# A graph layer with normalisation on one core: two batches normalised on ScalarE, mirrored blocks copied as 32-bit words, a negative moved to GpSimd, shell 0 carried through first

## The chip, the cores and the metric

The kernel runs on one core of a Trainium2 chip. The metric is the device time of one execution in microseconds; the times given are medians of several runs. TensorE (PE) multiplies matrices, VectorE (DVE), ScalarE (ACT) and GpSimd (POOL) work elementwise, SyncE (SP) issues the transfers. Each engine takes its instructions in the order written, and semaphores are the only order between engines.

## What is computed

```python
h = maximum(layernorm(x, axis=-1), 0)            # x: 8 x 2048 x 128, float32
HW = einsum('bnf,fo->bno', h, W)                 # W: 128 x 128
A_norm = relu((A + A.T) * 0.5)                   # A: 2048 x 2048
D = sum(A_norm, axis=1)
d = where(D > 0, D ** -0.5, 0)
L = eye(N) - d[:, None] * A_norm * d[None, :]
out = x + relu(einsum('nm,bmo->bno', L, HW))
```

## The kernel before

The 2048 rows are 16 blocks of 128. The kernel builds the symmetric matrix `mat` once, in two half-precision parts (a high part times -1/2048 and a low part), and multiplies it with `g`, the normalised x with the degree factor in it, for each of the eight batches. `g` holds three pieces by block of rows: piece 0 the rounded value, piece 1 the rest, piece 2 the negative of piece 0 divided by 2048. A product group is three matmuls of 512 columns each.

**Shells.** `mat` is built in 16 shells. Shell k is row block k from the diagonal rightwards (16-k blocks) and column block k below the diagonal. For shell k: TensorE transposes the column blocks (T, four blocks at a time, L717), VectorE adds them to the row (`sums`, L422), ScalarE takes the relu and the sum of the row (`relu`, L593), GpSimd scales it into the high half (`hi_half`, L328; shell 0's on ScalarE, L632), VectorE makes the low half (`lo_half`, L446). TensorE adds up the columns (C, `column_sums`, L738), VectorE adds them to `colacc` (`add_colsums`, L431), since row block k+1 needs for its degree the columns of the shells before it. TensorE also transposes the two halves (M, `mat_transposes`, L727) and ScalarE copies the result to the mirrored place (`mirror`, L602).

**Factors.** For each shell GpSimd runs a row of small operations (`factors`): `deg` (L336) waits for the relu of its shell and for `colacc` with the shell before; then `pre3` (L340), `inv3`, a power of -1/2 (L343), and `gain2` (L346), the factor of the normalisation for batches 0 and 1. Behind it come `copy_diag` (L321), a copy of the diagonal block, `variances` (L352) and `hi_half` of the next shell. `diagonal` (VectorE, L455) waits for `copy_diag`; `diagonal_hi` (ScalarE, L608) waits for it, and `diagonal_lo` (VectorE, L477) for that; with it the shell is done (`shell_done`).

**g of batches 0 and 1.** In the shells the first two batches are normalised as well: `statistics2` (VectorE, L437, L439, L440), `normalize2` (VectorE, L464, two instructions of 128x128, into one buffer `norm2`), `g_hi2` (ScalarE: relu to half precision, L614, and the negative, L616), `g_lo2` (VectorE, L470). Batch 0's products with block k (P, L745 to L747) need `g` and shell k, and stand in TensorE's order behind the transpositions.

**The order.** Every engine has its loop over s, written out by hand. VectorE in iteration s: `normalize2(s-2)`, `add_colsums(s-2)`, `diagonal_lo(s-2)`, the first sum of shell s, `g_lo2(s-2)`, the other sums, `lo_half(s-1)`, `statistics2(s)`, `diagonal(s-1)`. ScalarE: two mirrors of s-2, `relu(s)`, two mirrors of s-2, `diagonal_hi(s-1)`, `g_hi2(s-1)`. GpSimd: `factors(s-1)`, `copy_diag(s-1)`, `variances(s)`, `hi_half(s)`. TensorE takes the list `steps`: C(s-2), then T(s) and M(s-2) in turns, then as many product groups as `PRODUCTS[s]` says. `keep_warm` (L777) issues matmuls whose result isn't used, 44 ahead of step 1 and 50 ahead of step 2. SyncE loads shells ahead, four row buffers and two column buffers deep.

Behind the shells batch 0's results are multiplied with W and stored, and batches 1 to 7 follow with 64 product groups each, with TensorE nearly without a gap.

Of the kernel before, what the change touches and what calls it, by code (L numbers as in the profile page):

```python
# [5 lines left out]
ALU = mybir.AluOpType  # L6
ACT = mybir.ActivationFunctionType
F32 = mybir.dt.float32
F16 = mybir.dt.float16

P = 128
# [9 lines left out]
def gnn_kernel(nc: bass.Bass, x: bass.AP, adj: bass.AP, W: bass.AP, out: bass.AP):  # L21
# [43 lines left out]
    with ExitStack() as ctx:  # L65
# [14 lines left out]
        norm2 = sb("norm2", [P, 2, F], F32)  # L80
# [14 lines left out]
        gain2 = sb("gain2", [P, NB, 2], F32)  # L95
        y_in = sb("y_in", [P, NB], F32)
# [51 lines left out]
        gain2_done = sem("gain2_done")  # L148
        norm2_done = sem("norm2_done")
# [28 lines left out]

        x_blocks = x.rearrange("b (t p) f -> b p t f", p=P)
# [24 lines left out]
        PRODUCTS = [0, 0, 4, 4, 4, 4, 4, 3, 4, 3, 4, 3, 4, 3, 4, 3, 4, 5, 4]  # L204
        steps, products_done = [], 0
        for s in range(len(PRODUCTS)):
            step = [("C", s - 2, 0)] if 0 <= s - 2 < NB - 1 else []
            for i in range(NCH):
                if s < NB and i < len(blocks_of(s)):
                    step.append(("T", s, i))  # L210
                if 0 <= s - 2 < NB - 1 and i < len(blocks_of(s - 1)):
# [93 lines left out]
        def _(pool):  # L305
# [25 lines left out]
            def factors(k):  # L331

                pool.wait_ge(relu_done, k + 1)
                if k >= 1:
# [12 lines left out]
                                        ).then_inc(gain2_done, 1)  # L347

# [62 lines left out]
        def _(dve):  # L411
# [46 lines left out]
            def normalize2(k):  # L458

                dve.wait_ge(gain2_done, k + 1)  # L460
                if k >= 1:
                    dve.wait_ge(glo2_done, k)
                for b in range(2):
                    nc.vector.tensor_scalar(norm2[:, b, :], xln[:, k % XLN, b, :], mv2[:, k, b, 0:1],  # L464
                                            gain2[:, k, b:b + 1], ALU.subtract, ALU.mult).then_inc(norm2_done, 1)
# [18 lines left out]
            for s in range(NB + 2):  # L484
                if s >= 2:
# [389 lines left out]
```

## Time and profile before

| | |
|---|---|
| median of three runs | 426.83 us (426.74 to 428.06) |
| span of the profiled execution | 425.0 us |
| TensorE busy | 402.6 us (95%) |
| VectorE busy | 178.6 us (42%) |
| GpSimd busy | 137.4 us (32%) |
| ScalarE busy | 132.6 us (31%) |
| granted clock of TensorE, mean | 0.998 |

Times are microseconds from the span's start. A row of the timeline has the start, the duration, the engine, the line, the operation, what it writes and reads, and in brackets how long the engine had been idle before it and what ended that. Several instructions of one line may be merged in one row (x2). Matmuls are pipelined and their ends are modelled, so TensorE's busy time overstates what it does; the shares are averages over two parts with different limits.

### The profile page before, as it was taken

The numbers are of one execution on the slowest core, as the hardware profiler recorded it, in microseconds if no ns is written. First come the engines' busy times: TensorE is split into PE (matmuls) and PEld (weight loads), VectorE is DVE, ScalarE is ACT, GpSimd is POOL, SyncE is SP. The second block draws the span as 40 slices with busy tenths as digits, with TensorE's granted clock in tenths as the row PEclk, the third lists the DMA queues.
The fourth block names the chain that finished last, engine by engine and source line by source line (L and its number), as shares of the span: only waits on it lengthen the run. The fifth ranks groups of instructions, "written<-read, shape, count | busy, mean of one in ns | idle before, by whom it ended". The sixth has DMA issues, their size and how long they took to land.

```text
span 425.0 us, 7069 instructions
## 1 busy us (share of the span) xinstructions
PE 402.6 (95%) x2678; PEld 217.5 (51%) x2678; DVE 178.6 (42%) x553; ACT 132.6 (31%) x293; POOL 137.4 (32%) x183
## 2 busy tenths in 40 slices
PE   3888999988999999999999999999999999999996
PEld 2766666543544444444444444444444444444465
DVE  1599999974104700462026400650047004800002
ACT  2467888864510311131111311041104110411121
POOL 0245788774401531045104510451035201521120
PEclk9999999999999999999999999999999999999999
DMA  7997756402750014001400121011301140010001
GB/s 243 338 312 217 206 178 158 125 19 67 183 149 2 25 51 123 2 25 50 124 1 26 49 82 41 4 48 47 99 0 30 46 123 2 25 49 26 25 26 49
DMA packets 56457, 36.07 MB, mean 85 GB/s; under 512 B 1648, under 2 KB 54384, under 8 KB 56432
## 3 DMA queue, kind: packets, MB, share of 16 engines
q1 hardware_dynamic: 56432, 35.72, 29.1%
q8 instruction: 17, 0.28, 0.3%
q14 instruction: 8, 0.07, 0.0%
HBM read 27.33 MB, written 8.39 MB: 84 GB/s over the span
## 4 chain that ended last, share of the span: by engine, by line
PE 53%; DVE 30%; POOL 7%; issue 5%; ACT 2%; DMA 1%; SPq 1%; POOLq 0%; DVEq 0%; ACTq 0%
PE acc L745 15%; PE acc L747 15%; PE acc L746 15%; DVE stage L530 7%; DVE stats L518 4%; POOL rstd L380 4%; DVE mat L446 4%; DVE norm L464 3%; DVE stage L422 3%; PE acc L845 2%; DVE stage L510 2%; DVE mv L523 2%; PE tp L752 2%; DMA stage<-in_adj_dram 1%; PE tp L753 1%
## 5 line engine op out<-in xcount | busy, mean ns | idle before, releaser
L745 PE MATMUL acc<-mat,g 128*128 128x512 f16 x496 | 188.0, 379 | 1.6 <-DVE g L470 1.6
L747 PE MATMUL acc<-mat,g 128*128 128x512 f16 x496 | 188.0, 379 | 0.0
L746 PE MATMUL acc<-mat,g 128*128 128x512 f16 x496 | 188.0, 379 | 0.0
L510 DVE SCALAR_TENSOR_TENSOR stage<-stage,acc 128x512 f16<-128x512 f16 x31 | 21.2, 686 | 189.7 <-ACT stage L646 189.7
L747 PEld LDWEIGHTS acc<-mat,g 128*128 128x128 f16 x496 | 48.5, 98 | 58.5
L745 PEld LDWEIGHTS acc<-mat,g 128*128 128x128 f16 x496 | 48.6, 98 | 54.1 <-issue 2.5
L746 PEld LDWEIGHTS acc<-mat,g 128*128 128x128 f16 x496 | 48.5, 98 | 51.3
L372 POOL TENSOR_TENSOR stage<-stage 128x512 f32<-128x512 f32 x31 | 44.9, 1450 | 86.6 <-ACT stage L655 86.6
L655 ACT ACTIVATE stage<-tp,y_out 128x128 f32<-128x128 f32 x124 | 35.2, 369 | 88.6 <-PE tp L754 84.7
L646 ACT ACTIVATE stage<-acc 128x512 f16<-128x512 f32 x31 | 18.6, 601 | 85.5 <-PE acc L747 84.4
L530 DVE TENSOR_SCALAR stage<-stage,mv,gain 128x128 f32<-128x128 f32 x96 | 30.7, 395 | 22.6 <-POOL gain L382 22.6
L378 POOL TENSOR_SCALAR veps<-mv 128x16 f32<-128x16 f32 x6 | 1.6, 264 | 116.6 <-DVE mv L523 116.6
L717 PE MATMUL tp<-ident,stage 128*128 128x128 f32 x136 | 24.4, 300 | 13.2 <-DMA stage<-in_adj_dram 7.6
L676 ACT ACTIVATE g<-stage 128x1024 f16<-128x1024 f32 x12 | 12.8, 1068 | 71.8 <-DVE stage L530 71.8
L602 ACT ACTIVATE mat<-ft 128x1024 f16<-128x1024 f16 (+3 forms) x36 | 30.0, 870 | 0.1
L422 DVE TENSOR_TENSOR stage<-stage,tp 128x512 f32<-128x512 f32 (+3 forms) x40 | 23.3, 598 | 12.9 <-PE tp L717 12.9
L752 PE MATMUL tp<-w,stage 128*128 128x128 f16 x126 | 22.9, 220 | 2.4 <-DVE stage L510 1.5
L717 PEld LDWEIGHTS tp<-ident,stage 128*128 128x128 f32 x136 | 15.5, 149 | 16.4 <-issue 6.5
L754 PE MATMUL tp<-w,stage 128*128 128x128 f16 x126 | 22.8, 219 | 0.0
L753 PE MATMUL tp<-w,stage 128*128 128x128 f16 x126 | 22.8, 219 | 0.0
L389 POOL TENSOR_SCALAR g<-g 128x1024 f16<-128x1024 f16 x12 | 12.5, 1044 | 31.3 <-DVE g L538 31.3
L727 PE MATMUL ft<-ident,mat 128*128 128x128 f16 x240 | 19.3, 219 | 0.6 <-ACT mat L602 0.6
(69 smaller groups left out, 358.6 us busy)
## 6 DMA issues: line engine op xcount, KB each, us to landing
stage<-in_x_dram SPq DMA_DIRECT2D x16, 512.0 KB, 5.1
out_dram<-stage SPq DMA_DIRECT2D x31, 256.0 KB, 2.3
stage<-in_adj_dram SPq DMA_DIRECT2D x9, 256.0 KB, 5.0
xln<-in_x_dram SPq DMA_DIRECT2D x16, 128.0 KB, 3.9
stage<-in_adj_dram SPq DMA_DIRECT2D x2, 896.0 KB, 8.1
stage<-in_adj_dram SPq DMA_DIRECT2D x2, 832.0 KB, 8.8
stage<-in_adj_dram SPq DMA_DIRECT2D x2, 768.0 KB, 8.5
stage<-in_adj_dram SPq DMA_DIRECT2D x2, 704.0 KB, 5.8
```

The lines of the kernel that those rows point to most:

```text
L372: nc.gpsimd.tensor_tensor(o, o, xs[:, par, j * BPC:(j + 1) * BPC, :], ALU.add).then_inc(add_done, 1)
L422: nc.vector.tensor_tensor(row_part(k, j, n), row_part(k, j, n), tp[:, bank, 0:n * P], ALU.add).then_inc(sum_done, 1)
L510: nc.vector.scalar_tensor_tensor(out=u16[:, j % 2, 1], in0=u16[:, j % 2, 0], scalar=U_DOWN, in1=acc[:, j, :], op0=ALU.mult, op1=ALU.subtra ...
L530: i = nc.vector.tensor_scalar(norm[:, t, :], xs[:, par, t, :], mv[:, t, 0:1], gain[:, t:t + 1], ALU.subtract, ALU.mult)
L602: nc.scalar.activation(mat[:, j:j + n, :, k * P:(k + 1) * P], ft[:, c % 2, 0:n], ACT.Copy).then_inc(matT_stored, 1)
L655: i = nc.scalar.activation(o_sb[:, j % 2, t, :], tp[:, j % 2, t * P:(t + 1) * P], ACT.Relu, scale=y_out[:, j * BPC + t:j * BPC + t + 1])
L717: t = nc.tensor.transpose(tp[:, use % 2, b * P:(b + 1) * P], src, ident[:, :])
L745: nc.tensor.matmul(acc[:, j, :], g[:, par, m, 0, :], mat[:, m, 0, cols], start=(m == 0), stop=False)
L746: nc.tensor.matmul(acc[:, j, :], g[:, par, m, 1, :], mat[:, m, 0, cols], start=False, stop=False)
L747: return nc.tensor.matmul(acc[:, j, :], g[:, par, m, 2, :], mat[:, m, 1, cols], start=False, stop=(m == NB - 1))
L752: nc.tensor.matmul(o, u16[:, slot, 0, n], w16[:, 0], start=True, stop=False)
L753: nc.tensor.matmul(o, u16[:, slot, 0, n], w16[:, 1], start=False, stop=False)
```

## The change

It does five things.

- The normalisation of batches 0 and 1 goes from VectorE to ScalarE. GpSimd works out a shift (minus mean times gain) by two more small operations in `factors`, and ScalarE applies gain and shift with the relu in one activation for each batch. `norm2` becomes two buffers; `g_hi2` copies from it, and `g_lo2` becomes a plain subtraction.
- `mirror` copies half as many elements, read as 32-bit words.
- The negative (piece 2 of g) goes from ScalarE to GpSimd, as `g_neg2`. In GpSimd's loop `g_neg2(s-2)` is the first thing of iteration s, for s of 3 and more.
- Shell 0 is carried through to its products in step 1: VectorE makes its low half, diagonal and g ahead of shell 1's sums, ScalarE its g and two mirrors ahead of `relu(1)`, and TensorE's step 1 is written out.
- The 50 `keep_warm` matmuls ahead of step 2 are dropped.

```diff
-        norm2 = sb("norm2", [P, 2, F], F32)
+        norm2 = sb("norm2", [P, 2, 2, F], F32)
+        mat_words = mat.bitcast(U32)
+        ft_words = ft.bitcast(U32)
-        PRODUCTS = [0, 0, 4, 4, 4, 4, 4, 3, 4, 3, 4, 3, 4, 3, 4, 3, 4, 5, 4]
-        steps, products_done = [], 0
+        PRODUCTS = [0, 0, 0, 4, 4, 4, 4, 3, 4, 3, 4, 3, 4, 3, 4, 3, 4, 5, 4]
+        steps, products_done = [], NCH
...
+        steps[1] = [("T", 1, 0), ("T", 1, 1), ("M", 0, 0), ("M", 0, 1), ("P", 0, 0), ("P", 0, 1),
+                    ("T", 1, 2), ("M", 0, 2), ("T", 1, 3), ("M", 0, 3), ("P", 0, 2), ("P", 0, 3), ("C", 0, 0)]
...
# GpSimd, end of factors(k)
+                pool.wait_ge(gain2_done, k + 1)
+                for b in range(2):
+                    nc.gpsimd.tensor_scalar(shift2[:, k, b:b + 1], mv2[:, k, b, 0:1], gain2[:, k, b:b + 1], -1.0,
+                                            ALU.mult, ALU.mult).then_inc(shift2_done, 1)
# GpSimd, new function and loop
+            def g_neg2(k):
+                pool.wait_ge(ghi2_done, k + 1)
+                nc.gpsimd.tensor_scalar(g[:, :, k, 2, :], g[:, :, k, 0, :], -1.0 / LO_UP, 1.0, ALU.mult, ALU.mult
+                                        ).then_inc(gneg2_done, 1)
-            for s in range(NB + 1):
-                if s >= 1:
+            for s in range(NB + 2):
+                if s >= 3:
+                    g_neg2(s - 2)
+                if 1 <= s <= NB:
                     factors(s - 1)
                     copy_diag(s - 1)
+                if s == 1:
+                    g_neg2(0)
# VectorE
-                nc.vector.scalar_tensor_tensor(out=g[:, :, k, 1, :], in0=norm2[:, :, :], scalar=0.0,
-                                               in1=g[:, :, k, 0, :], op0=ALU.max, op1=ALU.subtract
-                                               ).then_inc(glo2_done, 1)
+                nc.vector.tensor_tensor(g[:, :, k, 1, :], norm2[:, k % 2], g[:, :, k, 0, :], ALU.subtract
+                                        ).then_inc(glo2_done, 1)
-            for s in range(NB + 2):
-                if s >= 2:
-                    normalize2(s - 2)
-                    if s - 2 < NB - 1:
-                        add_colsums(s - 2)
+            sums(0)
+            statistics2(0)
+            lo_half(0)
+            diagonal(0)
+            diagonal_lo(0)
+            g_lo2(0)
+            for s in range(1, NB + 2):
+                if s >= 3:
                     diagonal_lo(s - 2)
+                if 0 <= s - 2 < NB - 1:
+                    add_colsums(s - 2)
# ScalarE
-                    nc.scalar.activation(mat[:, j:j + n, :, k * P:(k + 1) * P], ft[:, c % 2, 0:n], ACT.Copy
-                                         ).then_inc(matT_stored, 1)
+                    nc.scalar.copy(mat_words[:, j:j + n, :, k * P // 2:(k + 1) * P // 2], ft_words[:, c % 2, 0:n]
+                                   ).then_inc(matT_stored, 1)
+                act.wait_ge(shift2_done, 2 * k + 2)
+                if k >= 2:
+                    act.wait_ge(glo2_done, k - 1)
+                for b in range(2):
+                    nc.scalar.activation(norm2[:, k % 2, b, :], xln[:, k % XLN, b, :], ACT.Relu,
+                                         scale=gain2[:, k, b:b + 1], bias=shift2[:, k, b:b + 1]
+                                         ).then_inc(norm2_done, 1)
                 act.wait_ge(norm2_done, 2 * k + 2)
-                nc.scalar.activation(g[:, :, k, 0, :], norm2[:, :, :], ACT.Relu).then_inc(ghi2_done, 1)
-                act.wait_ge(ghi2_done, k + 1)
-                nc.scalar.activation(g[:, :, k, 2, :], g[:, :, k, 0, :], ACT.Copy, scale=-1.0 / LO_UP
-                                     ).then_inc(gneg2_done, 1)
+                nc.scalar.activation(g[:, :, k, 0, :], norm2[:, k % 2], ACT.Copy).then_inc(ghi2_done, 1)
...
+                if s == 1:
+                    g_hi2(0)
+                    diagonal_hi(0)
+                    mirror(0, 0)
+                    mirror(0, 1)
...
-                if s >= 1:
+                if s >= 2:
                     diagonal_hi(s - 1)
                     g_hi2(s - 1)
# TensorE, mat_transposes(k, i)
+                if i == 0:
+                    pe.wait_ge(lo_done, k + 1)
...
-                if s == 2:
-                    keep_warm(50)
```

## Rows read from the trace of the kernel before

**Rows 1.** Busy time (and instructions) of each engine by stretch, then granted clock, DMA.

```profile
62.00:81.00 19.00, 18.02 (x191) 12.03 (x189) 18.86 (x54) 15.47 (x31) 15.15 (x29) 1.00 0.57 159
81.00:103.50 22.50, 19.66 (x141) 10.08 (x139) 16.34 (x64) 13.51 (x37) 15.05 (x38) 1.00 0.11 30
```

**Rows 2.** TensorE's waits to 140 us (total, times, longest); timeline: the warming matmuls.

```profile
PE tp L717 <- DVE colacc L431: 4.0, 7, 1.1
PE acc L745 <- DVE g L470: 1.6, 2, 1.1
...
19.09 2.96 PE L777 MATMUL acc<-ident 128*128 128x128 f16 x50
```

**Rows 3.** Chain that ended last, 93 to 98 us: start, duration, engine, result.

```profile
93.27 0.31 POOL diag L321
...
93.69 0.06 DVE diag L455
...
94.51 0.15 DVE colacc L431
...
94.80 0.20 POOL deg L336
...
95.11 0.70 POOL pre L340
...
95.88 0.89 POOL inv L343
...
96.88 0.26 POOL gain L346
...
97.23 0.31 POOL diag L321
```

**Rows 4.** Timeline, ScalarE: diagonal, rounded g, and four activations with a scale by partition.

```profile
94.07 0.31 ACT L608 ACTIVATE mat<-diag 128x128 f16<-128x128 f32 x1 [1.61 <-DVE diag L455]
94.62 0.42 ACT L614 ACTIVATE g<-norm 128x256 f16<-128x256 f32 x1 [0.24 <-DVE norm L464]
...
107.42 1.13 ACT L655 ACTIVATE stage<-tp,y_out 128x128 f32<-128x128 f32 x4
```

**Rows 5.** Timeline, GpSimd: `pre3` where nothing holds it, and 256 columns.

```profile
83.33 0.31 POOL L340 TENSOR_SCALAR pre<-deg 128x1 f32<-128x1 f32 x1
...
89.74 0.41 POOL L328 TENSOR_SCALAR mat<-stage 128x256 f16<-128x256 f32 x1
```

**Rows 6.** Timeline: `gain2` beside `lo_half(5)`, then `diagonal(5)` and `diagonal(7)`.

```profile
55.21 1.48 DVE L446 SCALAR_TENSOR_TENSOR mat<-mat,stage 128x1280 f16<-128x1280 f16 x1
55.22 1.60 POOL L346 TENSOR_SCALAR gain<-inv 128x2 f32<-128x2 f32 x1
57.32 0.35 DVE L455 SCALAR_TENSOR_TENSOR diag<-ident,pre,diag 128x128 f32<-128x128 f32 x1
...
68.17 0.35 DVE L455 SCALAR_TENSOR_TENSOR diag<-ident,pre,diag 128x128 f32<-128x128 f32 x1
```

**Rows 7.** Timeline: `hi_half(9)` on GpSimd and `diagonal_lo` on VectorE beside it.

```profile
73.61 0.95 POOL L328 TENSOR_SCALAR mat<-stage 128x768 f16<-128x768 f32 x1 [0.17 <-ACT stage L593]
...
73.86 0.84 DVE L477 SCALAR_TENSOR_TENSOR mat<-mat,diag 128x128 f16<-128x128 f16 x1
```

**Rows 8.** Timeline of the start: shell 0's high half, `gain2(0)`, `lo_half(0)`, `diagonal(1)`.

```profile
14.02 1.80 ACT L632 ACTIVATE mat<-stage 128x1920 f16<-128x1920 f32 x1
...
15.77 0.26 POOL L346 TENSOR_SCALAR gain<-inv 128x2 f32<-128x2 f32 x1
...
19.88 2.15 DVE L446 SCALAR_TENSOR_TENSOR mat<-mat,stage 128x1920 f16<-128x1920 f16 x1
...
30.58 0.32 DVE L455 SCALAR_TENSOR_TENSOR diag<-ident,pre,diag 128x128 f32<-128x128 f32 x1
```

**Rows 9.** Timeline of the shells' end: `diagonal(15)`, and the last shell's first product.

```profile
101.65 0.35 DVE L455 SCALAR_TENSOR_TENSOR diag<-ident,pre,diag 128x128 f32<-128x128 f32 x1 [2.02 <-POOL diag L321]
...
103.67 0.38 PE L745 MATMUL acc<-mat,g 128*128 128x512 f16 x1 [1.05 <-DVE g L470]
```

More of the change, by code:

```diff
@@ L9 @@
 F16 = mybir.dt.float16
+U32 = mybir.dt.uint32
 P = 128
@@ L95, in gnn_kernel @@
         gain2 = sb("gain2", [P, NB, 2], F32)
+        shift2 = sb("shift2", [P, NB, 2], F32)
         y_in = sb("y_in", [P, NB], F32)
@@ L148, in gnn_kernel @@
         gain2_done = sem("gain2_done")
+        shift2_done = sem("shift2_done")
         norm2_done = sem("norm2_done")
@@ L197, in col_loads @@
             return k // COLS + (k % COLS != 0)
-        PRODUCTS = [0, 0, 4, 4, 4, 4, 4, 3, 4, 3, 4, 3, 4, 3, 4, 3, 4, 5, 4]
-        steps, products_done = [], 0
+        PRODUCTS = [0, 0, 0, 4, 4, 4, 4, 3, 4, 3, 4, 3, 4, 3, 4, 3, 4, 5, 4]
+        steps, products_done = [], NCH
         for s in range(len(PRODUCTS)):
-            step = [("C", s - 2, 0)] if 0 <= s - 2 < NB - 1 else []
+            step = [("C", s - 2, 0)] if 1 <= s - 2 < NB - 1 else []
             for i in range(NCH):
@@ L210, in gnn_kernel @@
                     step.append(("T", s, i))
-                if 0 <= s - 2 < NB - 1 and i < len(blocks_of(s - 1)):
+                if 1 <= s - 2 < NB - 1 and i < len(blocks_of(s - 1)):
                     step.append(("M", s - 2, i))
@@ L456, in diagonal @@
                                                op0=ALU.mult, op1=ALU.subtract).then_inc(diag_done, 1)
[L458 to L465, printed above, removed]
             def g_lo2(k):
                 dve.wait_ge(ghi2_done, k + 1)
-                nc.vector.scalar_tensor_tensor(out=g[:, :, k, 1, :], in0=norm2[:, :, :], scalar=0.0,
-                                               in1=g[:, :, k, 0, :], op0=ALU.max, op1=ALU.subtract
-                                               ).then_inc(glo2_done, 1)
+                nc.vector.tensor_tensor(g[:, :, k, 1, :], norm2[:, k % 2], g[:, :, k, 0, :], ALU.subtract
+                                        ).then_inc(glo2_done, 1)
             def diagonal_lo(k):
@@ L482, in _ @@
             nc.vector.tensor_copy(ident16[:, :], ident[:, :]).then_inc(ident16_done, 1)
-            for s in range(NB + 2):
-                if s >= 2:
-                    normalize2(s - 2)
-                    if s - 2 < NB - 1:
-                        add_colsums(s - 2)
+            sums(0)
[6 more added lines that the diff above has]
+                if s >= 3:
                     diagonal_lo(s - 2)
+                if 0 <= s - 2 < NB - 1:
+                    add_colsums(s - 2)
                 if s < NB:
                     sums(s, 0, 1)
-                if s >= 2:
+                if s >= 3:
                     g_lo2(s - 2)
@@ L495, in _ @@
                     sums(s, 1)
-                if 1 <= s <= NB:
+                if 2 <= s <= NB:
                     lo_half(s - 1)
@@ L499, in _ @@
                     statistics2(s)
-                if 1 <= s <= NB:
+                if 2 <= s <= NB:
                     diagonal(s - 1)
@@ L611, in g_hi2 @@
             def g_hi2(k):
+                act.wait_ge(shift2_done, 2 * k + 2)
[5 more added lines that the diff above has]
+                                         ).then_inc(norm2_done, 1)
                 act.wait_ge(norm2_done, 2 * k + 2)
-                nc.scalar.activation(g[:, :, k, 0, :], norm2[:, :, :], ACT.Relu).then_inc(ghi2_done, 1)
-                act.wait_ge(ghi2_done, k + 1)
-                nc.scalar.activation(g[:, :, k, 2, :], g[:, :, k, 0, :], ACT.Copy, scale=-1.0 / LO_UP
-                                     ).then_inc(gneg2_done, 1)
+                nc.scalar.activation(g[:, :, k, 0, :], norm2[:, k % 2], ACT.Copy).then_inc(ghi2_done, 1)
             for s in range(NB + 1):
-                if s >= 2:
+                if s == 1:
[3 more added lines that the diff above has]
+                    mirror(0, 1)
+                if s >= 3:
                     mirror(s - 2, 0)
@@ L625, in _ @@
                     relu(s)
-                if s >= 2:
+                if s == 1:
+                    mirror(0, 2)
+                    mirror(0, 3)
+                if s >= 3:
                     mirror(s - 2, 2)
```

## The prediction, made before the changed kernel ran

> **What bounds the kernel now.** I read the stretches of the trace by engine first, then what TensorE waited for, then the chain of waits, then single rounds in order of time. The kernel has two parts: the shells (to 103.5 us of the profiled run) and the batches behind them, whose length the change doesn't touch. So only the start of the last shell's products counts, at 103.67 [rows 9]. While the shells are large, VectorE is the full engine: 18.86 of 19.00 us between 62 and 81, and in the last 22.5 us of the part no engine is (VectorE 16.34, GpSimd 15.05, ScalarE 13.51) [rows 1]. TensorE waits little by name: 4.0 us for `colacc`, 1.6 us for `g`, and 50 warming matmuls take 2.96 us [rows 2]. Those three, 8.6 us, are about what could be won if nothing new appeared.
>
> The chain shows what sets a round at the end. From one `copy_diag` to the next (93.27 to 97.23) it goes: `copy_diag` on GpSimd, `diagonal` on VectorE at +0.42, the column sum at +1.24, `deg` at +1.53, `pre3`, `inv3`, `gain2`, `copy_diag` at +3.96 [rows 3]. It is a ring of dependences, not a busy engine.
>
> **Part by part.**
> (a) Two normalisations leave VectorE, two activations join ScalarE. Beside a GpSimd operation a VectorE one with such operands is drawn out: `diagonal_lo` takes 0.84 us, ending 0.14 us behind the 0.95 us `hi_half` that began before it [rows 7]. So in rounds with a long `hi_half` the freed time is not won: the next VectorE step with two inputs in SBUF (`diagonal_lo`) waits for that same `hi_half`. I take 0 there for the first half of a round; the bound on the good side is about 0.3 us a round.
> The Trainium skill ("SBUF — State Buffer", section "Who interferes with whom") has the rule for this: a VectorE instruction with two SBUF inputs and a GpSimd one that reads SBUF exclude each other for the whole instruction. The rows just named agree. By it the new `g_lo2` (a tensor_tensor with both inputs in SBUF) excludes the new GpSimd step as the old one would; were it otherwise, the ring below would be 0.35 us shorter.
>
> (b) Two shift operations on GpSimd between `gain2` and `copy_diag`. Nearest row: `gain2` itself, the same operation on two elements, 0.26 us and 0.35 us to what follows [rows 3]. For one element I take 0.30 each, 0.60 together (0.5 to 0.7). They are in the ring, for `copy_diag`, `variances` and `hi_half` are queued behind them.
>
> (c) The negative of g on GpSimd. The nearest row is 0.41 us for 128x256 [rows 5]; I count 0.45 with a gap. What counts is its place: the loop issues `g_neg2(k)` ahead of `factors(k+1)`, and it waits for `ghi2(k)`, which ScalarE writes behind `diagonal_hi(k)`, which waits for `diagonal(k)`, which waits for `copy_diag(k)`. So GpSimd now waits for its own result by way of VectorE and ScalarE, and everything queued behind it (`factors`, the diagonal, the next `hi_half`) waits too. The new ring, from `diagonal(k)`: `diagonal_hi` at +0.38 [rows 3, 4]; first normalisation +0.25 and second +0.28 (four activations of this size with a scale by partition take 1.13 us, so 0.25 apart) [rows 4]; the second lasts 0.42 (0.37 to 0.48) with 0.03 for its own semaphore; `g_hi` 0.42 [rows 4]; 1.78 so far, and 0.15 to wake GpSimd (as 94.51 plus 0.15 to `deg` at 94.80) [rows 3]: 1.93. Then `g_neg2` 0.45, `deg` to `pre3` 0.31 and `pre3` to `inv3` 0.40 (0.31 long where nothing holds it, and a gap of 0.09), `inv3` to `gain2` 1.00, `gain2` 0.35, shifts 0.60, `copy_diag` to `diagonal` 0.42 [rows 3, 5]. Sum 5.46. If `g_lo2` or `lo_half` gets in ahead of `g_neg2`, up to 0.45 is added: in the row of `pre3` at 95.11, which took 0.69 [rows 3], such a delay already shows. I take 5.75 (5.3 to 6.2) against 3.96 before.
> The Trainium skill ("ScalarE: Activation LUTs", section "What ACT_TABLE_LOAD costs") gives an activation with two pointer operands 372 ns plus 0.833 ns an element, an estimate of 0.48 us for 128 columns. No such form is in this trace; with it the ring would be 5.5 instead of 5.46.
>
> (d) Mirrors copied as words. ScalarE is busy 13.51 of 22.5 us at the end [rows 1]; it is cheaper by something between nothing and half, and hidden. If the form were as slow as before nothing changes.
>
> (e) Shell 0 first, 50 warming matmuls out. `hi` ends at 15.82 and `lo_half(0)` then starts on VectorE for 2.15 us, while `gain2(0)` ends at 16.03 [rows 8]: the two shifts stand against that operation, as `gain2` at 55.22 did, which took 1.60 us, until `lo_half` from 55.21 was over [rows 6]. So: shifts and `copy_diag` 18.05 to 19.0, normalisations and `g_hi` to 19.95, `diagonal_hi(0)` to 20.3, `diagonal_lo(0)` and `g_lo2(0)` to 21.05, and only then the sums of shell 1. On TensorE the first two product groups (6 matmuls, 1.3 us) stand ahead of shell 1's third transposition, and C(0) behind all four, near 26. With `lo_half(1)` from about 28.9 to 30.95, and gain, shifts and copy behind it, `diagonal(1)` starts at about 32.4 against 30.58 [rows 8]: +1.8 (0 to +2.5; the low end if the shifts slip in before `lo_half(0)`). The warming matmuls and TensorE's earlier products give nothing back, as TensorE is not what is late.
>
> (f) Large shells, six rounds from `diagonal(1)` at 30.58 to `diagonal(7)` at 68.17 [rows 6, 8]. Here GpSimd's `gain2` is held by `lo_half` (0.98 us and more beyond its own length) and `diagonal` comes 0.63 us after `lo_half` ends at 56.69 [rows 6]. The two shifts are added behind that: +0.6 a round, +3.6 for six (bounds +1 and +6).
> (g) Small shells, eight rounds from 68.17 to 101.65, 33.48 us in all [rows 6, 9]. At 5.75 each: 46.0, +12.5 (5.3 gives +8.9, 6.2 gives +16.1).
> (h) The end. From `diagonal(15)` at 101.65 to the products at 103.67 are 2.02 us [rows 9]. New: 1.78 to the end of `g_hi`, 0.05 to 0.45 for `g_lo2` ahead of `g_neg2`, 0.45, and 0.24 to TensorE: 2.9, +0.9 (0.5 to 1.2).
>
> **Sum** against the profiled run: 425.0 + 1.8 + 3.6 + 12.5 + 0.9 = 443.8. The median of the runs is 426.83, 1.8 above that span, so 445.6.
>
> **The rivals.**
> 1. Faster: the ring doesn't decide, because GpSimd reaches `g_neg2` with `ghi2` long written. Then VectorE's relief and the words count, and about the 8.6 us above is won less the end's 0.9: 419. For it: VectorE is full to 81. Against it: the order in the loop. It would decide if the ring were under the old 3.96, and its parts add up to more than 5. Chance 0.05.
> 2. No change: the relief in the large rounds (2 us each, if nothing of it were lost to `hi_half`) pays for the small rounds: 12 us won, 12 lost, 427. Against: the row where `diagonal_lo` is held. 0.03.
> 3. Blocking piles up: `g_lo2` and `lo_half` both get ahead of `g_neg2`, and `gain2` misses its gap in every large round: 6.2 a small round and +1.0 a large one: 425.0 + 2.5 + 6 + 16.1 + 1.2, and 1.8 for the median: 452.6. 0.17.
> 4. TensorE's clock falls in the longer gaps. It was at its upper level of 2.4 GHz (1.00) in all windows [rows 1]. A small round has about 3 us of its work, at 1.2 GHz 6 and so just over the ring: some 4 us more, 450. 0.07.
> The forecast itself, with sizes between the bounds: 0.68.
>
> **How the numbers follow.** The good bounds together (0, +1, +8.9, +0.5) give 437.2, the bad ones 452.6; cases 1 and 2 are left out with 0.08. Not all bounds fall one way, but (c) is a sum of terms none of which I have seen in this order, so I widen a little below: 435 to 453. A measurement of this kernel tells 0.3% from no change. Faster 0.05, same 0.03, slower 0.92.
>
> **What would show it.** Right: in the small shells GpSimd sits idle for `ghi2` (ScalarE's `g`) ahead of the new negative, over 1 us a round; `copy_diag` to `copy_diag` is 5.3 to 6.2 us with little dependence on the shell's size; VectorE and TensorE have clear gaps there; the chain runs GpSimd, VectorE, ScalarE, GpSimd. `diagonal(1)` starts near 32.4 and the last products near 122. Wrong: rounds under 5 us, or GpSimd idle before `deg` for `colacc` as now. The forecast falls if ScalarE's `g_hi2(k)` can be done before GpSimd finishes `hi_half(k+1)` in the small shells too.

## The result, and the profile after

The changed kernel takes 448.23 us, median of four runs (447.52 to 448.43), against 426.9 for the kernel before beside it: ratio 1.0495, 95% interval 1.0479 to 1.0511. Its profiled execution has a span of 446.6 us, 21.6 above the 425.0 of before. One execution of f1 (below) took 606.0 us at a mean granted clock of 0.66, is counted in f1's median (423.55 without it) and is left out of its ratio. Busy time by stretch, as in [rows 1]; what the columns are stands there (after the stretch and its length: TensorE, its weight loads, VectorE, ScalarE, GpSimd, then granted clock, DMA share, GB/s):

```profile
62.00:81.00 19.00, 14.41 (x160) 9.95 (x156) 13.23 (x34) 10.98 (x27) 15.12 (x31) 1.00 0.48 134
81.00:103.50 22.50, 15.93 (x142) 9.66 (x143) 13.04 (x41) 11.37 (x31) 16.24 (x36) 1.00 0.23 71
103.50:122.00 18.50, 12.20 (x57) 5.09 (x55) 6.79 (x27) 6.91 (x23) 11.44 (x32) 0.91 0.01 2
```

VectorE is relieved, 13.23 of 19 us against 18.86 (part of that is that the rounds are longer; over the whole span it is busy 170.0 us against 178.6), and nothing is faster for it: no engine is full any more, and the last shell's products start at 124.1 instead of 103.7. The waits of the changed kernel up to 126 us (who waited for whom: total, times, longest) name the new one:

```profile
DVE diag L478 <- POOL diag L330: 22.3, 14, 3.2
...
POOL g L372 <- ACT g L639: 14.8, 14, 2.1
...
PE tp L747 <- DVE colacc L454: 8.3, 8, 2.0
...
PE acc L777 <- POOL g L372: 6.8, 3, 2.6
```

GpSimd's negative waits 14.8 us for ScalarE's g, a wait that didn't exist, and VectorE's `diagonal` waits 22.3 us for GpSimd's copy. One whole round of the small shells, from `diagonal(11)` to `diagonal(12)`, in the timeline of the changed kernel (idle time ahead in brackets):

```profile
98.55 0.35 DVE L478 SCALAR_TENSOR_TENSOR diag<-ident,pre,diag 128x128 f32<-128x128 f32 x1 [2.12 <-POOL diag L330]
...
98.94 0.31 ACT L626 ACTIVATE mat<-diag 128x128 f16<-128x128 f32 x1 [3.18 <-DVE diag L478]
99.15 0.86 ACT L635 ACTIVATE norm<-xln,shift,gain 128x128 f32<-128x128 f32 x2
...
99.49 0.15 DVE L454 TENSOR_TENSOR colacc<-colacc,tp 128x4 f32<-128x4 f32 x1
...
100.05 0.42 ACT L639 ACTIVATE g<-norm 128x256 f16<-128x256 f32 x1
...
100.50 0.42 DVE L484 TENSOR_TENSOR g<-norm,g 128x256 f16<-128x256 f32 x1 [0.39 <-ACT g L639]
100.55 0.64 POOL L372 TENSOR_SCALAR g<-g 128x256 f16<-128x256 f16 x1 [1.20 <-ACT g L639]
...
100.84 0.75 DVE L469 SCALAR_TENSOR_TENSOR mat<-mat,stage 128x384 f16<-128x384 f16 x1
101.15 0.48 POOL L345 TENSOR_TENSOR deg<-rowacc,colacc 128x1 f32<-128x1 f32 x1
...
101.75 0.31 POOL L349 TENSOR_SCALAR pre<-deg 128x1 f32<-128x1 f32 x1
...
102.15 0.89 POOL L352 TENSOR_TENSOR inv<-pre,minus_half 128x3 f32<-128x3 f32 x1
103.15 0.27 POOL L355 TENSOR_SCALAR gain<-inv 128x2 f32<-128x2 f32 x1
103.51 0.50 POOL L359 TENSOR_SCALAR shift<-mv,gain 128x1 f32<-128x1 f32 x2
103.97 0.30 POOL L330 TENSOR_SCALAR diag<-stage 128x128 f32<-128x128 f32 x1
...
104.38 0.35 DVE L478 SCALAR_TENSOR_TENSOR diag<-ident,pre,diag 128x128 f32<-128x128 f32 x1 [2.12 <-POOL diag L330]
```

Read it as a ring, times from the start of `diagonal`: `diagonal`, `diagonal_hi` at +0.39, two normalisations, g until +1.92, the negative at +2.00, `deg`, `pre3`, `inv3`, `gain2`, two shifts, the copy, and the next `diagonal` at +5.83, with each engine idle while the others have the work. `colacc`, on which `deg` waited before, is complete at 99.64 and has to wait 1.5 us until GpSimd comes back to it.

By stretches, the starts of `diagonal` compared with those of before [rows 6, 8, 9] (32.39, 74.05 and 121.19 in the changed kernel):

| | before | after | difference | predicted |
|---|---|---|---|---|
| start, to `diagonal(1)` | 30.58 | 32.39 | +1.8 | +1.8 |
| six large rounds | 37.59 | 41.66 | +4.1 | +3.6 |
| eight small rounds | 33.48 | 47.14 | +13.7 | +12.5 |
| `diagonal(15)` to the first product | 2.02 | 2.89 | +0.9 | +0.9 |
| the rest | 321.3 | 322.5 | +1.2 | 0 |

The start, in the timeline of the changed kernel: `gain2(0)` slips in ahead of `lo_half(0)`, the first shift doesn't and is held until it ends.

```profile
16.23 0.27 POOL L355 TENSOR_SCALAR gain<-inv 128x2 f32<-128x2 f32 x1
16.30 2.19 DVE L469 SCALAR_TENSOR_TENSOR mat<-mat,stage 128x1920 f16<-128x1920 f16 x1 [2.37 <-ACT mat L662]
16.59 2.04 POOL L359 TENSOR_SCALAR shift<-mv,gain 128x1 f32<-128x1 f32 x1
```

And the end, from the last `diagonal` to the first product of the last shell:

```profile
121.19 0.35 DVE L478 SCALAR_TENSOR_TENSOR diag<-ident,pre,diag 128x128 f32<-128x128 f32 x1 [3.17 <-POOL diag L330]
...
123.14 0.43 DVE L484 TENSOR_TENSOR g<-norm,g 128x256 f16<-128x256 f32 x1 [0.93 <-ACT g L639]
123.19 0.64 POOL L372 TENSOR_SCALAR g<-g 128x256 f16<-128x256 f16 x1 [2.11 <-ACT g L639]
...
124.08 0.38 PE L777 MATMUL acc<-mat,g 128*128 128x512 f16 x1 [2.64 <-POOL g L372]
```

What I had put a size on only for the small shells is TensorE's clock (rival 4). The same view by stretch shows it fall behind a stretch in which TensorE had little to do (0.67 and 0.66 of 2 us):

```profile
28.00:30.00 2.00, 0.67 (x5) 0.25 (x3) 1.85 (x4) 0.62 (x1) 1.69 (x5) 1.00 1.11 367
30.00:32.00 2.00, 0.66 (x26) 0.67 (x27) 1.92 (x5) 1.17 (x2) 1.91 (x4) 1.00 0.90 290
32.00:34.00 2.00, 1.78 (x20) 1.45 (x17) 1.23 (x2) 1.19 (x4) 1.84 (x4) 0.58 1.16 324
34.00:36.00 2.00, 1.48 (x10) 1.42 (x11) 1.72 (x5) 0.78 (x2) 1.67 (x5) 0.50 0.90 315
...
124.00:126.00 2.00, 1.92 (x6) 0.83 (x7) 0.08 (x1) 0.60 (x1) 0.32 (x2) 0.62 1.15 329
```

0.50 is the level of 1.2 GHz. There the round from `diagonal(1)` to `diagonal(2)` took 8.75 us (41.14 less 32.39). The fall behind the shells' end, where TensorE is the bound, goes with the 1.2 us of the table's last line: in the profiled runs of e4 and e8 (below), where the clock falls there too, the rest takes 322.5 us; in those of e2, e3, e5 and f2, where it stays at 1.00, 321.3 as before.

### The profile page after: what moved, and what is told of

It reads as the page before. It is cut to its first block, busy times and chain, and to the rows that moved or that the text cites. A ratio compares the mean times of both kernels' runs of the same rounds, so it can differ in the third digit from the quotient of the medians.

```text
span 446.6 us, 7014 instructions
## 1 busy us (share of the span) xinstructions
PE 406.1 (91%) x2628; PEld 218.7 (49%) x2628; DVE 170.0 (38%) x521; ACT 127.9 (29%) x309; POOL 155.2 (35%) x231
## 4 chain that ended last, share of the span: by engine, by line
PE 51%; POOL 18%; DVE 17%; issue 7%; ACT 2%; DMA 1%; SPq 1%; POOLq 0%; DVEq 0%
PE acc L777 14%; PE acc L779 14%; PE acc L778 14%; DVE stage L548 7%; DVE stats L536 4%; POOL rstd L403 4%; POOL inv L352 3%; PE acc L875 2%; POOL shift L359 2%; POOL mat L337 2%; POOL g L372 2%; DVE mv L541 2%; PE tp L784 2%; POOL gain L355 2%; DMA stage<-in_adj_dram 1%
## 5 line engine op out<-in xcount | busy, mean ns | idle before, releaser
L747 PE MATMUL tp<-ident,stage 128*128 128x128 f32 x136 | 25.7, 314 | 17.5 <-DVE colacc L454 8.3
L445 DVE TENSOR_TENSOR stage<-stage,tp 128x512 f32<-128x512 f32 (+3 forms) x40 | 23.6, 600 | 11.9 <-PE tp L747 11.7
L747 PEld LDWEIGHTS tp<-ident,stage 128*128 128x128 f32 x136 | 16.5, 156 | 21.1 <-DVE colacc L454 10.1
L759 PE MATMUL ft<-ident,mat 128*128 128x128 f16 x240 | 20.7, 230 | 0.5 <-DVE mat L469 0.5
L759 PEld LDWEIGHTS ft<-ident,mat 128*128 128x128 f16 x240 | 17.7, 104 | 4.9 <-issue 0.8
```

What stands on the lines that cost most here:

```text
L445: nc.vector.tensor_tensor(row_part(k, j, n), row_part(k, j, n), tp[:, bank, 0:n * P], ALU.add).then_inc(sum_done, 1)
L747: t = nc.tensor.transpose(tp[:, use % 2, b * P:(b + 1) * P], src, ident[:, :])
L759: t = nc.tensor.transpose(ft[:, c % 2, b, h, :], mat[:, k, h, (j + b) * P:(j + b + 1) * P], ident16[:, :])
```

## The experiments

The theory: GpSimd's negative of g, issued ahead of `factors`, closes a ring over VectorE and ScalarE, and that ring's length is the small shells' round. The rivals: GpSimd simply has more work or is held by VectorE's operations; the chain over ScalarE's normalisations and the shifts costs by itself; TensorE's clock is the cause. Ratios are to the kernel before, run beside it on the same chip; there it took 428.1 us for e1 to e4, 427.0 for e5 to e8 and 427.1 for f1 to f4, so that across these groups the ratios are to be compared and not the medians. Rounds are differences of the starts of `diagonal` in the profiled runs: the six large ones go from `diagonal(1)` to `diagonal(7)`, a small one is the mean of the eight from there to `diagonal(15)`.

| kernel | median, us | ratio (interval) | six large rounds | one small round |
|---|---|---|---|---|
| before | 426.9 | 1 | 37.6 | 4.18 |
| changed | 448.23 | 1.0495 (1.0479 to 1.0511) | 41.7 | 5.89 |
| e1, negative last | 481.67 | 1.1245 (1.1223 to 1.1268) | 73.7 | 6.42 |
| e2, negative on ScalarE | 434.02 | 1.0128 (1.0104 to 1.0151) | 38.9 | 4.44 |
| e3, before with negative on GpSimd | 435.0 | 1.0172 (1.0152 to 1.0192) | 38.5 | 5.09 |
| e4, more warming | 446.38 | 1.0427 (1.041 to 1.0445) | 40.1 | 5.88 |
| e5, e2 with the old start | 429.36 | 1.006 (1.004 to 1.008) | 37.9 | 4.41 |
| e6, before with the copy first | 423.33 | 0.9912 (0.9887 to 0.9936) | 37.7 | 3.58 |
| e7, e5 with the copy first | 426.52 | 1.000 (0.9985 to 1.0015) | 36.7 | 4.09 |
| e8, changed with the old start | 444.9 | 1.0415 (1.0389 to 1.0441) | 40.3 | 5.89 |
| f1, e6 with warming | 423.57 | 0.9922 (0.9909 to 0.9934) | 37.7 | 3.58 |
| f2, changed with the copy first | 442.74 | 1.0384 (1.0364 to 1.0404) | 38.7 | 5.33 |
| f3, negative behind the copy | 457.23 | 1.0712 (1.0697 to 1.0728) | 54.5 | 5.42 |
| f4, f1 with words | 422.95 | 0.9907 (0.9893 to 0.9921) | 37.4 | 3.59 |

**e1: the negative as the last thing of an iteration.**

```diff
             for s in range(NB + 2):
-                if s >= 3:
-                    g_neg2(s - 2)
                 if 1 <= s <= NB:
...
                         hi_half(s)
+                if s >= 3:
+                    g_neg2(s - 2)
```

> The changed kernel with one thing moved: the negative of g on GpSimd is the last thing of iteration s instead of the first, so that factors, diagonal copy, variances and hi_half aren't queued behind ScalarE's g any more. Theory (a ring through copy_diag, diagonal, diagonal_hi, g_hi, negative, factors): the small shells fall from 5.9 us a round to about 4.45 (deg to copy_diag 2.54 as now, diagonal +0.42, column sum +0.94, and GpSimd's own hi_half and negative in between), 8 rounds save 11.5 us, the large ones 1 to 3: 433 to 437. Rival (GpSimd has too much work, or is held by VectorE's operations with two inputs, wherever the negative stands): 445 to 449.

Both forecasts missed: 481.67. The six large rounds became 73.7 us instead of 41.7. GpSimd's and TensorE's rows around 95 us in its timeline:

```profile
91.39 0.19 POOL L345 TENSOR_TENSOR deg<-rowacc,colacc 128x1 f32<-128x1 f32 x1 [7.02 <-DVE colacc L454]
...
95.81 1.05 POOL L337 TENSOR_SCALAR mat<-stage 128x1024 f16<-128x1024 f32 x1
96.82 0.40 POOL L372 TENSOR_SCALAR g<-g 128x256 f16<-128x256 f16 x1
...
97.48 0.59 PE L777 MATMUL acc<-mat,g 128*128 128x512 f16 x1 [4.49 <-POOL g L372]
...
102.22 0.19 POOL L345 TENSOR_TENSOR deg<-rowacc,colacc 128x1 f32<-128x1 f32 x1 [5.00 <-DVE colacc L454]
```

Now GpSimd idles 5 to 7 us for `colacc`: the products of step s wait for the negative, the negative stands behind `hi_half(s)`, the column sums stand behind the products on TensorE, and the degree of the next shell needs the column sums. I had moved a step off one ring and onto a longer one, by way of an engine I hadn't followed. TensorE's clock was down there as well (0.67 to 0.84 between 40 and 120 us); what share of the time is the clock's was not separated. From step 13 on TensorE is over a shell behind with its products (by `PRODUCTS` no step from there on has a product of shell s-2), so the new ring can't close, and there the round was as expected: the last three small rounds took 4.47, 4.47 and 4.17 us (the forecast was 4.45), against 5.71, 5.56 and 5.54 in the changed kernel, with the same operations on every engine.

**e2: the negative back on ScalarE, behind g.**

```diff
-                if s >= 3:
-                    g_neg2(s - 2)
...
-                if s == 1:
-                    g_neg2(0)
...
                 nc.scalar.activation(g[:, :, k, 0, :], norm2[:, k % 2], ACT.Copy).then_inc(ghi2_done, 1)
+                act.wait_ge(ghi2_done, k + 1)
+                nc.scalar.activation(g[:, :, k, 2, :], g[:, :, k, 0, :], ACT.Copy, scale=-1.0 / LO_UP
+                                     ).then_inc(gneg2_done, 1)
```

> The changed kernel with the negative of g back on ScalarE behind g_hi, all else as changed (shifts, normalisation on ScalarE, words, shell 0 first). Theory: the ring is gone with it; a small round is the column-sum ring of before plus the two shifts, 4.2 to 4.6 us against 4.2 before: 432 to 436, so the rest of the change together costs 5 to 9 us over the kernel before. Rival (it is the longer chain by ScalarE's two normalisations and the shifts that costs): 442 or more.

434.02, and a small round is 4.44 us: as the theory had it. The shifts and ScalarE's normalisations are still there, so they aren't what made 5.9 out of 4.2. `diagonal(1)` started at 34.67 here, TensorE's clock having fallen at 22 us, and it fell once more at 32.

**e3: the kernel before with the negative on GpSimd, ahead of `factors`.**

```diff
+            for s in range(NB + 2):
+                if s >= 2:
+                    g_neg2(s - 2)
+                if 1 <= s <= NB:
                     factors(s - 1)
                     copy_diag(s - 1)
...
-                nc.scalar.activation(g[:, :, k, 2, :], g[:, :, k, 0, :], ACT.Copy, scale=-1.0 / LO_UP
-                                     ).then_inc(gneg2_done, 1)
```

> The kernel before with one part of the change: the negative of g on GpSimd as the first thing of iteration s. Theory: the ring closes here too, but shorter, by VectorE's norms: diagonal to g_hi's end 1.35, negative to 2.1, then deg to copy_diag 2.0 and 0.42: 4.6 to 4.9 us a small round against 4.2, 0 to 0.3 in the large ones, 0.5 at the end: 430 to 434. Rival (the place of the negative is harmless without the rest): 426 to 428.

435.0, 1 us above the range (by the ratio to the kernel before, 0.2 above it): this one part, alone, costs 1.72%. The direction is the theory's; a small round took 5.09 us on average instead of 4.6 to 4.9. The last four, 4.82, 4.80, 4.53 and 4.67, lie in the range or just under it; the excess is in the first four, 5.84, 5.50, 5.50 and 5.07. There GpSimd, late by the negative, comes to `inv3` or `pre3` when `lo_half` has just begun: `inv3` takes 1.66 us instead of 0.89 in the round from 68.84 to 74.68.

```profile
71.98 1.08 DVE L454 SCALAR_TENSOR_TENSOR mat<-mat,stage 128x896 f16<-128x896 f16 x1
72.14 1.66 POOL L343 TENSOR_TENSOR inv<-pre,minus_half 128x3 f32<-128x3 f32 x1
```

**e4: 45 warming transpositions at the start of step 3.**

```diff
                     keep_warm(44)
+                if s == 3:
+                    pe.wait_ge(matT_stored, f_before[1])
+                    for _ in range(45):
+                        nc.tensor.transpose(ft[:, 0, 0, 0, :], ident16[:, :], ident16[:, :])
```

> The changed kernel with 45 warming transpositions into the unused ft bank at the start of step 3, where TensorE sat idle from 28.6 to 31 us and its granted clock then was 0.50 to 0.58 from 32 to 38 us. Theory: the clock stays at 1.00 there; diagonal(2) comes 0.5 to 1.5 us earlier and the kernel takes 446.7 to 447.8 (the small rounds stay at 5.9). Rival (the clock's fall is what made the change slower): under 440. Other rival: no change, 448.2, as TensorE isn't what is late.

446.38, a little under the range: 1.9 us less than the changed kernel by the medians, 2.9 by the ratios. The small rounds stay at 5.88, so the clock isn't what makes them long. In the profiled run the round from `diagonal(1)` to `diagonal(2)` fell from 8.75 to 7.14 us with the clock at 1.00 there, but the clock fell earlier (0.70 between 20 and 24 us) and `diagonal(1)` came at 33.96, so the span was about the same, 446.5. That execution was the slowest of the four, 448.28 against 446.12 to 446.42, so the profile doesn't show what the others won. How much warming alone would give stays open; by these numbers it is 2 to 3 us of the 21.

**e5: e2 with the start of before.** Steps, VectorE's and ScalarE's order for shell 0 and the 50 warming matmuls as before; what is left of the change are the two normalisations on ScalarE with the shifts, and the words.

```diff
-        PRODUCTS = [0, 0, 0, 4, 4, 4, 4, 3, 4, 3, 4, 3, 4, 3, 4, 3, 4, 5, 4]
-        steps, products_done = [], NCH
+        PRODUCTS = [0, 0, 4, 4, 4, 4, 4, 3, 4, 3, 4, 3, 4, 3, 4, 3, 4, 5, 4]
+        steps, products_done = [], 0
...
-        steps[1] = [("T", 1, 0), ("T", 1, 1), ("M", 0, 0), ("M", 0, 1), ("P", 0, 0), ("P", 0, 1),
-                    ("T", 1, 2), ("M", 0, 2), ("T", 1, 3), ("M", 0, 3), ("P", 0, 2), ("P", 0, 3), ("C", 0, 0)]
...
+                if s == 2:
+                    keep_warm(50)
```

> The changed kernel with the negative on ScalarE and the start of before (shell 0 isn't carried through first, the 50 warming matmuls are back); left of the change are the normalisation on ScalarE with the two shifts, and the words. Theory of the start: in the kernel with the negative on ScalarE diagonal(1) started at 34.67 instead of 30.58, partly with TensorE at its lower clock; with the old start it is back near 30.6, so 3 to 4 us less than that kernel's 434.0: 429 to 432. Rival (the start is made up for by TensorE's earlier products): 433 to 435.

429.36. `diagonal(1)` is back at 30.25. The six large rounds take 37.9 us, against 37.6 in the kernel before: what VectorE's relief wins there, something else loses. The round from `diagonal(4)` to `diagonal(5)`, first the start of it in the kernel before (the rest is in [rows 6]), then e5:

```profile
51.33 0.32 DVE L455 SCALAR_TENSOR_TENSOR diag<-ident,pre,diag 128x128 f32<-128x128 f32 x1
```

```profile
51.00 0.35 DVE L472 SCALAR_TENSOR_TENSOR diag<-ident,pre,diag 128x128 f32<-128x128 f32 x1 [0.42 <-POOL diag L328]
...
54.54 1.48 DVE L463 SCALAR_TENSOR_TENSOR mat<-mat,stage 128x1280 f16<-128x1280 f16 x1
...
57.12 0.35 DVE L472 SCALAR_TENSOR_TENSOR diag<-ident,pre,diag 128x128 f32<-128x128 f32 x1 [0.42 <-POOL diag L328]
```

`lo_half` starts 3.54 us behind `diagonal` instead of 3.88, and the next `diagonal` comes 1.10 us behind its end instead of 0.63, as the two shifts now stand between. Over the six rounds the first part is 1.9 us shorter and the second 2.2 us longer. No run has the shifts without the relief, so each of the two is read from the timeline only.

**e6: the kernel before with the diagonal copy ahead of `factors`.**

```diff
+                    copy_diag(s - 1)
                     factors(s - 1)
-                    copy_diag(s - 1)
```

> The kernel before with GpSimd's diagonal copy issued ahead of factors instead of behind it (it only needs the relu). Theory (a ring of dependences sets the small shells): copy_diag, 0.35, leaves the ring, and diagonal can start behind pre3, but norms still wait for gain2 on VectorE ahead of the column sums: about 3.4 to 3.7 us a small round instead of 4.2, 8 rounds, 4 to 6 us less: 421 to 424. Rival (the engines' load sets the round, TensorE's 3.2 us and its waits): within 1 us of before.

423.33, 0.9% under the kernel before: two lines exchanged. In its timeline `diagonal(7)` and `diagonal(15)`:

```profile
69.42 0.32 DVE L455 SCALAR_TENSOR_TENSOR diag<-ident,pre,diag 128x128 f32<-128x128 f32 x1
...
98.04 0.35 DVE L455 SCALAR_TENSOR_TENSOR diag<-ident,pre,diag 128x128 f32<-128x128 f32 x1 [0.21 <-POOL pre L340]
```

28.62 us for eight rounds, 3.58 each, inside the 3.4 to 3.7 worked out from the ring. No work was taken from any engine.

**e7: e5 with the copy first.** The edit is that of e6.

> As the kernel with the old start and the negative on ScalarE, and with the diagonal copy ahead of factors. Theory: now neither inv3 nor gain2 nor the shifts lie between the degree and the column sum, only pre3, diagonal, diagonal_hi, diagonal_lo (about 2.3 us); GpSimd's own work of about 3.7 us a round sets the small rounds: 3.6 to 3.9 instead of 4.2 to 4.5: 422 to 426. Rival (VectorE's relief is what counts, not the ring): no different from the same kernel with the copy behind factors.

426.52, just above the range: level with before, 0.6% under e5. The small round fell from 4.41 to 4.09 and not to 3.6 to 3.9. Busy time from 80 to 95 us, first of e7, then of e6:

```profile
80.00:95.00 15.00, 13.36 (x110) 7.30 (x108) 8.93 (x37) 10.33 (x30) 12.90 (x34) 1.00 0.16 43
```

```profile
80.00:95.00 15.00, 14.92 (x123) 8.85 (x124) 14.62 (x56) 12.16 (x30) 12.13 (x31) 1.00 0.21 58
```

With the two shifts GpSimd is busy 12.90 of 15 us and, but for the gaps between its operations, never idle; the trace shows no wait of GpSimd for another engine in that stretch: the bound is now GpSimd's own row of operations. Without them (e6) VectorE is full, 14.62 of 15, and the round is shorter. e7 and e6 differ in the place of the normalisation and in the words, and the words are worth 0.6 us at most (f4), so the normalisation is better left on VectorE.

**e8: the changed kernel with the start of before.** The edit is that of e5, with the negative as the change has it.

> The changed kernel with the start of before and the 50 warming matmuls, all else as changed (negative on GpSimd ahead of factors). Theory: the small rounds stay at 5.9, diagonal(1) comes 1.8 us earlier and TensorE's clock doesn't fall in the start: 443.5 to 446. Rival (the start costs nothing): 447.5 to 448.5.

444.9, in the range: the start of the change costs 3.3 us (in the profiled runs 2.1 by `diagonal(1)`, which comes at 30.25, and 1.3 in the large rounds, the clock being 1.00 to 80 us), and e8 against e5 (the same kernel but for the negative's place) is 15.5 us.

**f1: e6 with 16 warming matmuls in step 2.**

```diff
                         mat_transposes(k, i, *blocks_of(k + 1)[i])
+                        if (k, i) == (0, 0):
+                            keep_warm(16)
```

> The kernel before with the diagonal copy ahead of factors, and 16 more warming matmuls in step 2, where TensorE sat idle for 1.2 us (24 to 25 us) and its clock then was 0.50 in the profile of the kernel with the copy first alone. Theory: the clock stays at 1.00, diagonal(1) is back at 30.6 from 31.7, and the kernel takes 421.5 to 423 (1 us less than 423.3). Rival (the fall was chance of that execution): 423.3 within 0.4.

423.57, no different from e6: the rival holds. The fall in e6's profile (0.76 and 0.50 in the two stretches from 24 to 28 us) belongs to that one execution, which took 424.4 us, at a mean clock of 0.994; e6's other three took 423.2 to 423.4 at 0.998.

**f2: the changed kernel with the copy first.** The edit is that of e6.

> The changed kernel with the diagonal copy ahead of factors, nothing else. Theory of the ring: copy_diag was a link between factors(k) and g(k); now g(k) waits for the shifts only, and the ring is negative 0.64, deg 0.3, pre3 0.4, inv3 1.0, gain2 0.36, shifts 0.5, 0.1, two normalisations 0.9, g 0.42, 0.1 to wake GpSimd: 4.7 to 5.1 us a small round instead of 5.9, so 6 to 10 us less: 438 to 442. Rival (a ring isn't what sets the rounds but the sum of GpSimd's operations): 447 to 449, as none is taken away.

442.74, 0.7 us above the range and 1% under the changed kernel, though no operation of GpSimd is gone: the ring again. A small round took 5.33 us, 0.2 more than the range, for a reason that the expectation had overlooked: in this order `copy_diag` stands between the negative and `deg`, so it is still a link of the ring, and it is held by `lo_half` besides (0.87 to 0.33 us in rounds 9 to 13, counted by the `diagonal` that begins them, instead of 0.30). What left the ring is `diagonal` and `diagonal_hi`.

**f3: the negative between the copy and `variances`.**

```diff
             for s in range(NB + 2):
-                if s >= 3:
-                    g_neg2(s - 2)
                 if 1 <= s <= NB:
                     factors(s - 1)
                     copy_diag(s - 1)
+                if s >= 3:
+                    g_neg2(s - 2)
```

> The changed kernel with the negative between copy_diag(s-1) and variances(s), so that it neither holds factors nor stands behind hi_half(s). The kernel with the negative behind hi_half took 481.7, by a ring over relu, hi_half, negative, TensorE's products and column sums, and back to the degree. Theory: here the products of step s wait for copy_diag(s-1) only. Large shells, ring over TensorE: negative 0.6, products 2.6, column sums 0.8, colacc and deg 0.5, deg to copy_diag 2.5 to 3.5: 7 to 8 us a round (6.9 in the changed kernel); small shells, where TensorE is over a shell behind: 4.5 to 4.9 instead of 5.9. 436 to 443. Rival: TensorE's ring holds in the small shells too, 450 or more.

457.23, slower than the changed kernel and 14 us above the theory's range; it lies where the rival had it (450 or more). The ring over TensorE is there and longer than I had it: 9.1 us a large round on average, and 9.0 to 10.3 from the third on, where it closes, instead of 7 to 8. It also holds in the first small rounds (8.11, 6.23 and 5.91 us), as the rival said. Its timeline, GpSimd and TensorE:

```profile
55.16 1.94 POOL L359 TENSOR_SCALAR shift<-mv,gain 128x1 f32<-128x1 f32 x2
57.06 0.30 POOL L330 TENSOR_SCALAR diag<-stage 128x128 f32<-128x128 f32 x1
57.34 0.40 POOL L372 TENSOR_SCALAR g<-g 128x256 f16<-128x256 f16 x1
...
57.99 0.59 PE L777 MATMUL acc<-mat,g 128*128 128x512 f16 x1 [3.08 <-POOL g L372]
```

TensorE waits 3.08 us for the negative, and then works at its lower clock (matmuls 0.43 us apart instead of 0.22), which my sum had not: six of the step's twelve product matmuls and the transpositions among them ran at half pace, some 1.7 us more (an estimate from those distances). The last three small rounds, out of TensorE's ring, took 4.51, 4.51 and 4.21 us, the first two as expected and the third under it.

**f4: f1 with the mirrored blocks as words.** The edit is the change's own.

> As the kernel before with the copy first and the 16 warming matmuls, and with the mirrored blocks copied as 32-bit words. Theory: ScalarE isn't late anywhere, so nothing: within 0.7 us of the same kernel without the words. Rival: mirrors hold TensorE's transpositions now that rounds are shorter: 1 to 2 us less.

422.95, the fastest of all, 0.93% under the kernel before. Against f1 it is 0.6 us less, within the forecast of nothing (0.7 us); the two intervals overlap, so a gain by the words isn't shown.

## Why the prediction was right, point by point

It said 445.6 us, 435 to 453; measured 448.23. The mechanism that carries most of it, the ring in the small rounds, is shown. The term for the large rounds came out near by luck, as (a) and (f) tell. By its own steps:

(a) VectorE's relief worth nothing in the large rounds: not so. In e5 the way from `diagonal` to `lo_half` is 0.20 to 0.37 us shorter in each, about the 0.3 that I gave as the good bound. That `diagonal_lo` is held by `hi_half` can be read in the changed kernel: at 41.83 us it took 1.40 us beside a `hi_half` that began at 41.62 and lasted 1.47. It takes back only part of the relief. That the two exclude each other, the Trainium skill's rule ("SBUF — State Buffer", section "Who interferes with whom"), was borne out here and in the start, where the shift beside `lo_half` took 2.04 us and not 0.27; no run was made without such a pair, so the cause of the holding itself rests on those rows.

(b) The shifts, taken at 0.60 together: from the first to the copy it is 0.46 us. e5 against before tells what they and ScalarE's normalisations cost in a small round, less what the relief wins: 4.41 against 4.18.

(c) The ring. Predicted 5.46 from its terms and 5.75 with a part of the delays, measured 5.89 on average, from 6.34 in the first small round to 5.54 in the last, so it does depend on the shell's size, which the prediction said it would little. The terms that were off: the negative takes 0.64 in every small round, since `g_lo2` starts 0.05 us ahead of it each time and holds it; and `deg` takes up to 0.75 instead of 0.19 where `lo_half` follows at once (in the first two rounds it is `pre3`, 1.11 and 0.87 instead of 0.31). I had these as "up to 0.45", and in the round shown above they are that, 0.44. Beside them two small errors nearly cancel: g ends at +1.92 and not at +1.78, and the shifts take 0.14 less. The two normalisations took 0.86 us together, 0.48 each; the Trainium skill's figure ("ScalarE: Activation LUTs", section "What ACT_TABLE_LOAD costs") came to 0.48. e1, e2, e8 and f2 together show that it is the ring: taking the negative from ahead of `factors` back to ScalarE is worth 15.5 us (e8 against e5), exchanging two other operations of GpSimd, with none taken away, 4.7 (f2 against the changed kernel by the ratios; 5.5 by the medians), and with the negative behind them and no second ring closed the last rounds fall to 4.47, 4.47 and 4.17 (e1).

(d) The words: nothing, or 0.6 us at most (f4 against f1).

(e) The start: predicted +1.8 by `diagonal(1)`, measured +1.8 in the profiled run. But e8 puts the start's cost at 3.3 us. What failed there is the sentence that TensorE gives nothing back because it isn't late. It gives back less than nothing: with two long gaps in the start and no warming matmuls its clock falls at 22 us, between 30 and 32 us, or at both. Where it falls at 30 to 32 the next round takes 8.2 to 8.9 us, against 7.35 in e8; where it falls at 22 `diagonal(1)` itself comes later (33.96 us in e4, whose edit acts only behind it, against 32.39). Of the changed kernel one execution is traced, without the early fall; +1.8 holds for that one.

(f) Large rounds: +4.1 against +3.6, by luck. The step said that the two shifts add 0.6 to each of the six rounds. They do stand behind `lo_half` as it said, but e5, which has them, is 0.3 us over before in all six together, by (a). (Nor is `gain2` held in every large round of the kernel before: only from the fourth on, by 1.34, 1.07 and 0.74 us.) What made 4.1 are two other things, 1.3 in the first round, by the clock, and 2.4 in the last two (6.74 and 6.50 us, against 5.65 and 5.20 before, 5.75 and 5.30 in e5 and again 6.74 and 6.50 in e8), where the ring over the negative already sets the round; the other three rounds add 0.4. The fifth, in the changed kernel:

```profile
62.98 0.68 POOL L372 TENSOR_SCALAR g<-g 128x256 f16<-128x256 f16 x1 [0.73 <-ACT g L639]
...
64.11 1.35 DVE L469 SCALAR_TENSOR_TENSOR mat<-mat,stage 128x1152 f16<-128x1152 f16 x1
...
64.32 1.88 POOL L352 TENSOR_TENSOR inv<-pre,minus_half 128x3 f32<-128x3 f32 x1
...
67.55 0.35 DVE L478 SCALAR_TENSOR_TENSOR diag<-ident,pre,diag 128x128 f32<-128x128 f32 x1 [1.42 <-POOL diag L330]
```

The negative waits for g, `inv3` comes to stand beside `lo_half` and takes 1.88 us instead of 0.89, and `gain2`, the shifts and the copy follow it.

(g), (h): +13.7 against +12.5, by the terms under (c), and +0.9 as worked out, though e5, without the negative on GpSimd, has +0.6 of it already. The prediction had nothing for the rest, which took 1.2 us more with the clock down.

Rival 4, the clock in the gaps, was right in part: it fell between 108 and 112 us (0.65) and behind the shells' end. In the small shells it cost nothing: the round from `diagonal(12)`, at 0.50 from 108 us on, took 5.71 us, and 5.70 in e8, where the clock was back at 1.00 for most of it; the round from `diagonal(11)` took 5.83 in both, at 1.00 in the changed kernel and at 0.50 from 98 us on in e8. Behind the shells' end it goes with 1.2 us. Rival 3, blocking piled up, had 6.2 for a small round; the measured 5.89 lies nearer to my 5.75. Rivals 1 and 2 fell with the measured time and with GpSimd's 14.8 us of waiting for g.

By ratio the 21 us are made up of 2.5 for normalisation, shifts and words (e5), 15.2 for the negative (e8 less e5) and 3.4 for the start (changed less e8). In the profiled runs of e8 and e5, 15.8 us apart, the negative's share falls in these places: 2.4 in the large rounds, 11.9 in the small ones, 0.3 between `diagonal(15)` and the first product, and 1.2 behind it.

## What to carry to other kernels

When no engine is full, write down the ring of who waits for whom across the in-order queues, add up its links from the trace, and ask of every moved operation which ring its new place closes; follow the result to every consumer, TensorE too, for e1 and f3 closed a second one. An operation that needs nothing late should stand ahead of the one that waits: the diagonal copy moved so gave 0.9% for nothing. Relieving the busiest engine pays only if what is put on another engine for it doesn't stand in the chain: here about 0.3 us a large round was won on VectorE and lost again to two small operations of GpSimd. And a total that comes out near the forecast doesn't show its terms: compare each stretch with a run that lacks the part.

## What I had not expected of the hardware

- TensorE's clock: a stretch of 4 us with 1.33 us of work was followed by 1.2 GHz for about 7 us, in which the pitch of 512-column matmuls went from 0.22 to 0.43 us. It fell at different places in executions of nearly the same kernel (22 us in e2, 32 in the changed kernel). In e6's profiled execution it fell at 25 us and cost about 1 us (424.4 against 423.2 to 423.4 in the others), so one profile doesn't tell what warming is worth.
- Two engines that wait for the same result don't meet it evenly: in the small shells of the changed kernel VectorE starts about 0.03 us and GpSimd 0.08 us behind the end of ScalarE's g, so VectorE's operation is first in all eight rounds, and GpSimd's 0.40 us operation becomes 0.64.
- ScalarE copied 512 words from PSUM in 0.57 us, against 1.01 for the same bytes as 1024 half-precision values.
